# A graph network layer on one core: weights in pieces, slots decoded inside the projection, and last turns cut to the groups that can be needed

**Profiler page.** How to read it: one execution, slowest core, us unless ns; L and a number is a source line. 1 busy time by engine, 2 the same in 40 slices (tenths; PEclk the granted TensorE clock), 3 DMA queues, 4 the chain that set the end, 5 groups by cost and what they waited for, 6 DMA issues and landing times. The chain is left out here.

```text
span 7653.5 us, 106718 instructions
## 1 busy us (share of the span) xinstructions
PE 5373.7 (70%) x19514; PEld 3464.7 (45%) x19514; DVE 4414.1 (58%) x12206; ACT 2447.1 (32%) x7784; POOL 5089.6 (67%) x5387
## 2 busy tenths in 40 slices
PE   7999777777777777665656566776666666666664
PEld 3443444444444444443434344444555555555553
DVE  8871777777433333554555544336666666666667
ACT  2333111111111111000000000005666666666666
POOL 0000777777777776777777777774777777777774
PEclk9999999999999998777777777668999999999998
DMA  4445444444444445555555553332333333333333
GB/s 158 153 168 189 138 147 147 146 147 146 149 149 157 152 152 162 152 147 150 145 149 148 148 138 113 111 111 83 106 105 106 106 106 106 106 106 105 106 106 101
DMA packets 431691, 1017.25 MB, mean 133 GB/s; under 512 B 161112, under 2 KB 227032, under 8 KB 406405
## 3 DMA queue, kind: packets, MB, share of 16 engines
q0 software_dynamic: 255552, 698.40, 32.7%
q1 hardware_dynamic: 119266, 187.63, 7.3%
q10 hardware_dynamic: 56800, 130.45, 4.8%
HBM read 791.00 MB, written 225.08 MB: 133 GB/s over the span
## 5 line engine op out<-in xcount | busy, mean ns | idle before, releaser
L1025 POOL DMA_INDIRECT gathered_f<-table_f,index x1716 | 1640.1, 956 | 705.6 <-issue 485.3
L1820 POOL DMA_INDIRECT gathered_z<-z_table,index x1824 | 1729.6, 948 | 563.8 <-issue 459.4
L1422 POOL DMA_INDIRECT gathered_b<-table_b,index x1716 | 1629.5, 950 | 551.5 <-issue 475.0
L1565 PE MATMUL ps_sum_b<-gathered_b,match_b 128*128 128x257 f32 x3432 | 1310.1, 530 | 804.8 <-DMA gathered_b<-table_b,index 568.3
L1565 PEld LDWEIGHTS ps_sum_b<-gathered_b,match_b 128*128 128x128 f32 x3432 | 819.2, 258 | 1282.3 <-issue 653.8
L1208 PE MATMUL ps_sum_f<-gathered_f,match_f 128*128 128x257 f32 x3432 | 975.9, 414 | 564.7 <-DMA gathered_f<-table_f,index 510.5
L1959 PE MATMUL ps_o<-gathered_z,probT 128*128 128x258 f32 x3648 | 1026.8, 430 | 389.3 <-ACT probT L1861 389.3
L1208 PEld LDWEIGHTS ps_sum_f<-gathered_f,match_f 128*128 128x128 f32 x3432 | 639.5, 199 | 952.0 <-DMA gathered_f<-table_f,index 521.2
L1475 DVE TENSOR_TENSOR acc_b<-acc_b,ps_sum_b 128x257 f32 x858 | 362.9, 423 | 1123.3 <-PE ps_sum_b L1565 1100.5
L1959 PEld LDWEIGHTS ps_o<-gathered_z,probT 128*128 128x128 f32 x3648 | 723.9, 208 | 591.8 <-issue 334.9
L1086 DVE TENSOR_TENSOR acc_f<-acc_f,ps_sum_f 128x257 f32 x858 | 362.7, 423 | 975.7 <-PE ps_sum_f L1208 955.5
(11 more groups left out here) (270 smaller groups left out, 5948.1 us busy)
## 6 DMA issues: line engine op xcount, KB each, us to landing
table_f<-acc_b ACTq DMA_DIRECT2D x98, 1024.0 KB, 4.2
table_b<-acc_b SPq DMA_DIRECT2D x98, 1024.0 KB, 4.6
feat_b<-in_edge_attr_dram SPq DMA_DIRECT2D x66, 781.2 KB
gathered_z<-z_table,index POOLq DMA_INDIRECT x1824
gathered_f<-table_f,index POOLq DMA_INDIRECT x1716
gathered_b<-table_b,index POOLq DMA_INDIRECT x1716
slots_sb_a<-sorted_f SPq DMA_DIRECT2D x456, 8.0 KB
z_table<-z_row SPq DMA_DIRECT2D x49, 129.0 KB, 2.1
```

Of the source, the lines that this page charges most:

```text
L1025: pool.indirect_dma_start(gathered[:, q, u, 0:D], None, rows_of_f, bass.IndirectOffsetOnAxis(ap=index[:, q, u:u + 1], axis=0)).then_inc(la ...
L1422: pool.indirect_dma_start(gathered[:, q, u, 0:D], None, rows_of_b, bass.IndirectOffsetOnAxis(ap=index[:, q, u:u + 1], axis=0)).then_inc(la ...
L1565: last = nc.tensor.matmul(ps_sum[:, q % SUM_BANKS, 0:COUNT + 1], match[:, q, u, :], gathered[:, q, u, 0:COUNT + 1], start=(u == 0), stop=( ...
L1820: pool.indirect_dma_start(gathered[:, q, u, 0:DENOM + 1], None, z_table.ap(), bass.IndirectOffsetOnAxis(ap=index[:, q, u:u + 1], axis=0)). ...
```

**Starting point.**

| what | us |
|---|---|
| time, median of 3 runs | 7656.06 |
| time of the profiled execution | 7655.27 |
| its span | 7653.5 |
| first matmul of the projection | starts 46.60 |
| first gather of the forward pass | starts 771.09 |
| first gather of the backward pass | starts 3035.23 |
| last gather of the backward pass | starts 5193.44 |
| first work after the barrier behind it | starts 5200.92 |
| last gather of the attention | starts 7582.42 |
| PE busy in `ps_table` (392 blocks) | 759.8 |
| PE busy in `ps_sum_f` (858 groups) | 975.9 |

**Computes.**

```python
# x: 6250 x 256, edges sorted by dst, 16 relations, edge_attr: 206250 x 64
def _typed_pass(feat, W, bias, src_idx, dst_idx, etypes, norm_per_edge, n):
    proj = jnp.einsum('ni,rio->rno', feat, W)
    m = proj[etypes, src_idx] + bias
    m = m * norm_per_edge[:, None]
    return segment_sum(m, dst_idx, num_segments=n)
...
m_forward = _typed_pass(feat, Wf, forward_bias, src, dst, etypes, norm_f, n)
m_backward = _typed_pass(feat, Wb, backward_bias, dst, src, etypes, norm_b, n)
s = feat @ loop_weight
h = s + s + self_bias + m_forward + m_backward      # then layernorm(x + h)
...
z = x @ W.T
e = leaky_relu(z[src] @ a_src + z[dst] @ a_dst + edge_attr @ a_e, 0.2)
alpha = exp(e - segment_max(e)[dst]) / segment_sum(...)[dst]
out = layernorm(x + segment_sum(alpha[:, None] * z[src], dst))
```

**Change tried.** Stage one: x is loaded ahead of the weights, Wf comes in four pieces of four relations, each with a semaphore, and the first tile waits for a piece at every second block. The transposes that the slot decoding needs stand two pairs of tiles earlier in TensorE's order, and the stores of the owner tables move from ScalarE to SyncE. Forward pass: the last six Wb tiles are projected in the last four laps, two blocks in every three groups, and none is left for the turns behind the laps. Forward and backward pass: 8 groups follow the laps, not 12. Attention: 451 groups, not 456. For the backward pass the last row of `prepare` for the last-but-one tile moves behind the last `add`. Some rings of semaphores in the attention become single ones.

```diff
+    LAST = (E + NT * (SIZE_M - 1)) // SIZE_M - LAPS * STRIP      # 8
+    FILLED = (E + NT * (SIZE - 1)) // SIZE                       # 451
...
+                sp.wait_ge(owner_made, 1)
+                for table, columns, here in ((owner_b, GC_M, owner_i[0]), (owner_m, GC_M, owner_i[1]), (owner_a, GC, owner_i[2]),
+                                             (start_a, GC, start_i), (first_a, GC, first)):
+                    sp.dma_start(table.ap().rearrange("(p c) -> p c", c=columns), here[:, :]).then_inc(owner_stored, 16)
...
-                pe.wait_ge(w_landed, 16 * KC)
-                project(0, 0, 0)
+                await_x(0, 0, 0)
+                for g in range(2 * BLOCKS):
+                    if g % 2 == 0:
+                        pe.wait_ge(w_piece[g // 2], 16 * KC)
+                    project_block(0, 0, g)
...
-                with pe.Fori(COUNT_AT + 1, PAIRS) as pair:
+                with pe.Fori(COUNT_AT + 1, PAIRS - 2) as pair:
                     project(0, pair, 0)
                     project(0, pair, 1)
-                project(0, PAIRS, 0)
 
                 pe.wait_ge(rows_masked, 1)
...
                 last.then_inc(rows_turned, 1)
+                with pe.Fori(PAIRS - 2, PAIRS) as pair:
+                    project(0, pair, 0)
+                    project(0, pair, 1)
+                project(0, PAIRS, 0)
...
-                for k in range(KC):
-                    act.dma_start(w_rel[:, k, :, :], Wf[:, k * P:(k + 1) * P, :].rearrange("r i o -> i r o"))\
-                        .then_inc(w_landed, 16)
...
                 load_x(0, 0)
+                for piece in range(len(w_piece)):
+                    some = slice(piece * (R // 4), (piece + 1) * (R // 4))
+                    for k in range(KC):
+                        act.dma_start(w_rel[:, k, some, :], Wf[some, k * P:(k + 1) * P, :].rearrange("r i o -> i r o"))\
+                            .then_inc(w_piece[piece], 16)
...
-                act.wait_ge(owner_made, 1)
-                for table, columns, here in ((owner_b, GC_M, owner_i[0]), (owner_m, GC_M, owner_i[1]), (owner_a, GC, owner_i[2]),
...
+                FULL_LAP = LAPS - 4
...
+                    if fixed and lap >= FULL_LAP:
+                        b = (lap - FULL_LAP) * (STRIP // 3 * 2) + m // 3 * 2 + m % 3
+                        return (FULL_LAP + b // (2 * BLOCKS), b % (2 * BLOCKS)) if m % 3 < 2 else None
...
                     def rest():
-                        for m in range(2 * RING):
+                        for m in range(LAST):
                             sum_group(LAPS * LAP + m // RING, m % RING)
-                            for g in tail_blocks(m):
-                                project_block(LAPS + g // (2 * BLOCKS), g % (2 * BLOCKS))
...
-                            if m in (3, 5, 7, 9):
+                            if m in (3, 5, 7):
                                 prepare(LAPS, (m - 3) // 2)
-                        add(LAPS * LAP + 1, RING - 1)
+                        add(LAPS * LAP + 1, LAST - 1 - RING)
...
+                        prepare(LAPS, 3)
                         for k in range(4):
                             prepare(LAPS + 1, k)
...
+                    for i in range((TURNS - 1) * RING, FILLED):
+                        gather(TURNS - 1, i % RING)
```

More of the change, by code:

```diff
@@ L112, in gnn, with landed_before @@
     assert CW * SUPERS == EC and SUBS * SUB == CW and SUPERS % 2 == 0 and SORT_LAPS + 3 < LAPS
+    LAST = (E + NT * (SIZE_M - 1)) // SIZE_M - LAPS * STRIP
+    FILLED = (E + NT * (SIZE - 1)) // SIZE
+    def landed_before(passes, q):
+        return passes * 16 * GROUP_M * (TURNS_M if q < LAST - RING else TURNS_M - 1)
+    assert RING < LAST <= 2 * RING and (TURNS - 1) * RING < FILLED <= TURNS * RING
     assert TURNS_M == LAPS * LAP + 2 and NT == LAPS + 2 and STRIP == 2 * SUBS * LAP
@@ L170, in gnn @@
         w_landed = sem("w_landed")
+        w_piece = [sem("w_piece0"), sem("w_piece1"), sem("w_piece2"), sem("w_piece3")]
         def in_register(eng, value):
@@ L846, in _ @@
                     act.wait_ge(proj_stored[half], NT * 16)
-                act.wait_ge(owner_made, 1)
-                for table, columns, here in ((owner_b, GC_M, owner_i[0]), (owner_m, GC_M, owner_i[1]), (owner_a, GC, owner_i[2]),
-                                             (start_a, GC, start_i), (first_a, GC, first)):
-                    act.dma_start(table.ap().rearrange("(p c) -> p c", c=columns), here[:, :]).then_inc(owner_stored, 16)
         def batches_of(first, last=()):
@@ L935, in laps @@
                         one_lap(lap, False)
-                    with eng.Fori(SORT_LAPS + 3, LAPS) as lap:
+                    with eng.Fori(SORT_LAPS + 3, FULL_LAP) as lap:
+                        one_lap(lap, False)
+                    for lap in range(FULL_LAP, LAPS):
                         one_lap(lap, False)
@@ L944, in block_at, with block_of @@
                     return m // 2 if m % 2 and m < 4 * BLOCKS else None
-                def tail_blocks(m):
-                    return range(4 * BLOCKS * m // (2 * RING), 4 * BLOCKS * (m + 1) // (2 * RING))
+                FULL_LAP = LAPS - 4
+                assert (NT - FULL_LAP) * 2 * BLOCKS == (LAPS - FULL_LAP) * (STRIP // 3) * 2
+                def block_of(lap, m):
+                    fixed = isinstance(lap, int)
+                    if m < 0:
+                        if fixed and lap == 0:
+                            return None
+                        lap, m = lap - 1, m + STRIP
+                        fixed = isinstance(lap, int)
+                    if fixed and lap >= FULL_LAP:
+                        b = (lap - FULL_LAP) * (STRIP // 3 * 2) + m // 3 * 2 + m % 3
+                        return (FULL_LAP + b // (2 * BLOCKS), b % (2 * BLOCKS)) if m % 3 < 2 else None
+                    g = block_at(m, fixed and lap == 0)
+                    return None if g is None else (lap, g)
                 @block.sync
@@ L993, in one_lap @@
                             stage(lap * LAP + m // RING, m % RING)
[L994 to L999, removed]
+                            there = block_of(lap, m - RING)
+                            if there is not None:
+                                copy_block(*there)
                     def rest():
-                        for m in range(2 * RING):
+                        for m in range(LAST):
                             stage(LAPS * LAP + m // RING, m % RING)
[L1004 to L1011, removed]
-                            for g in tail_blocks(m):
-                                copy_block(LAPS + g // (2 * BLOCKS), g % (2 * BLOCKS))
+                            there = block_of(LAPS, m - RING) if m < RING else None
+                            if there is not None:
+                                copy_block(*there)
+                        act.wait_ge(staged[(LAST - 1) % RING], TURNS_M)
+                        for q in range(LAST - RING, RING):
+                            act.sem_inc(staged[q], 1)
                     laps(act, one_lap, rest)
@@ L1055, in _ @@
                     for q in range(RING):
-                        pool.wait_ge(landed[q], LANDED_BEFORE[1])
+                        pool.wait_ge(landed[q], landed_before(1, q))
                 @block.vector
@@ L1192, in rest @@
                                 add(LAPS * LAP + (m // RING - 1), RING - 1)
-                        add(LAPS * LAP + 1, RING - 1)
+                        add(LAPS * LAP + 1, LAST - 1 - RING)
+                        dve.wait_ge(added[LAST - 1 - RING], TURNS_M + 1)
+                        for q in range(LAST - RING, RING):
+                            dve.sem_inc(matched[q], 1)
+                            dve.sem_inc(added[q], 1)
                     laps(dve, one_lap, rest)
@@ L1216, in project_block @@
                             if fixed and t == 0:
-                                pe.wait_ge(w_landed, 32 * KC)
+                                pe.wait_ge(w_landed, 16 * KC)
                             pe.wait_ge(x_ready, t * 16 + 16)
@@ L1250, in one_lap @@
                             sum_group(lap * LAP + m // RING, m % RING)
-                            g = block_at(m, isinstance(lap, int) and lap == 0)
-                            if g is not None:
-                                project_block(lap, g)
+                            there = block_of(lap, m)
+                            if there is not None:
+                                project_block(*there)
                             if sorts and m % 3 == 2:
@@ L1266, in rest @@
                     def rest():
-                        for m in range(2 * RING):
+                        for m in range(LAST):
                             sum_group(LAPS * LAP + m // RING, m % RING)
-                            for g in tail_blocks(m):
-                                project_block(LAPS + g // (2 * BLOCKS), g % (2 * BLOCKS))
+                        pe.wait_ge(summed[LAST - 1 - RING], TURNS_M + 1)
```

(69 more changed lines are left out.)

5 lines of the change are left out of this document (2 added, 3 removed).

**Estimate beforehand.** Stage one was taken as bound by TensorE's projection, the three passes by POOL's gather issue rate, with serial stretches at barriers. Start and stage one 12, forward 29, backward 6, attention 25, less 2, made 70 us: 7586 us, range 7574 to 7604.

**After the run.** The edit saved 0.98% of the run time.

| | before, us | after, us |
|---|---|---|
| median | 7655.85 (4 runs, 7653.02 to 7661.83) | 7581.23 (4 runs, 7578.41 to 7582.41) |
| span of the profiled execution | 7653.5 | 7580.2 |
| start to first forward gather | 771.09 | 756.14 |
| first to last forward gather | 2236.36 | 2226.75 |
| last forward to first backward gather | 27.78 | 7.79 |

The ratio is 0.9902 (95% interval 0.989 to 0.9915). The seven stretches, cut at starts of instructions that both traces have, differ by -14.95, -9.61, -19.99, -9.84, +5.83, -24.43 and -0.31 us: together -73.30, which is the difference of the spans.

A forecast was written before the change was run, and what follows sets the result against it.

The forecast's parts named there:

- The early start: Start of stage one: first tile begins well ahead of 46.60 us, but all beyond 2.7 us is waited away at edge counts.
- The step that missed: End of stage one: with decoding inside the projection, the barrier hangs on the last table stores; 9.6 us saved, 12.3 with start.
- The end of the forward pass: Last forward to first backward gather: 27.8 us falls to about 9 without 16 projection blocks and their stores, 19 saved.
- The rival: Last four forward laps at lower clock: some 80 us each instead of 45, adding 140, near 7726; slower given 0.03.
- The allowance of 2 us for slips: Last four forward laps: TensorE needs 43.8 us where POOL needs 45.3, so 2 us is set against the gain.
- The backward pass: Backward pass: four groups of two gathers fewer save 10 us, less about 4 for work behind the last sum: 6.
- The attention: Attention: five groups of four gathers fewer, 20 x 1.26 = 25 us saved.
- 29: Forward pass: 19 us at its end plus 10 us for four groups of two gathers fewer.

**Why the prediction was right, and where a step missed.**

The kernel took 7581.2 us, 74.6 less, where 7586 was forecast with 7574 to 7604. The main cause is twofold. 36 gathers are no longer made in passes whose pace the gathers set, and the three stretches in which gathers run are 43.9 us shorter (9.61, 9.84 and 24.43). And work that stood in line at two barriers is gone: 19.99 us at the end of the forward pass, and 14.95 ahead of its first gather, the head start included. Of this 5.83 us came back at the end of the backward pass. The largest single stretch is the attention, 24.43 us. The next is the one from the last forward to the first backward gather: 27.78 us before, 7.79 after, and 31.78 with the last two tiles projected behind the laps again (7607.9 us).

- **The early start was forecast to be waited away at the edge counts but for 2.7 us; the wait came, and 1.5 us were left.** The first matmul moved from 46.60 to 29.53 us, TensorE then waited 6.70 us for the edge counts and ran their products at a granted clock of 0.50, and the next block came 1.5 us earlier than before. With the weights loaded whole again the kernel took 7583.1 us, which is hardly a difference: in three kernels with the changed stage one the first gather started at 754.50, 755.97 and 756.14. With the counts taken up one pair of tiles later it took 7569.5, and the first forward gather moved from 756.14 to 746.29. What was not foreseen is the price of the idleness: the count products with their neighbours took 6.57 us (263.46 to 270.03) instead of 3.25, so 3.3 us of a 4.8 us lead went. VectorE's counts also started 2.3 us earlier (31.75 instead of 34.02), which raised the lead from the expected 2.7 to 4.8 us.

- **The step that missed is what held the barrier at the end of stage one.** It was read as: the decoding ends at 764.13, take it away and the barrier hangs on the table stores, 9.6 us, with the start 12.3. The edge gave 14.95 us. With the transposes that the decoding needs put back at the end and the stores of the small owner tables left early, the first gather came at 762.60; with these owner stores put back on ScalarE and the decoding left early, at 772.24, later than the 771.09 of before. So the decoding was the second thing in line, and the five small owner stores behind the Wb load were the last: moving the decoding alone would have gained nothing here. The forecast came near because the change moves both, and that is luck. The trace of before had it in the wait of SyncE's queue, which ended with the fifth of these stores.

  The size too can be followed. With the weights loaded whole, so without the head start, the first gather came at 757.89: the two moves gave 13.2 us, not 9.6. ScalarE's last issue ahead of the barrier then ended at 755.98, 8.15 us ahead of 764.13; in the kernel before it ended at 754.43, and the transposes, now ahead of the last tiles, push the end of the projection back. The gather followed it by 1.9 us, where in the kernel before it came 6.96 us behind the decoding; the other 5.05 us are there. The start gave less than forecast and this edge more, and the sum hid both.

  The Trainium skill, "DMA: Bandwidth & Descriptors", section "Anatomy of one DMA — SWDGE (gpsimd) path", puts the fixed cost of a DMA near 2.0 us, for DMAs issued by GpSimd. In the kernel after, where SyncE issues them near 580 us, the `owner_b` store landed in 2.0 us and the `first_a` store, in the middle of seven gathers, in 11.7, off the path; before, issued by ScalarE behind 4 MB of weights, the five took 6.6 to 11.8 us. There the measurement decides. In its section "Latency and other measured facts" the page says that the access latency of HBM rises from 0.2 us on average to 2 us at high load. These stores rise the same way but by more, 4.6 to 9.8 us over the 2.0, and no run here separates load from queueing.

- **The end of the forward pass was forecast at 19 us and gave 20.0**, by comparison with the backward barrier, where nothing was left. Moving the blocks into the laps cost no pace: from the first to the last forward gather the time fell by 9.61 us for eight gathers fewer, where 10 was forecast. The rival, that four laps of 43.8 us of TensorE work in 45.3 us of gathers would fall to the lower clock, did not happen. In the 200 us from 2780 on PE was busy for 166.9 us at 0.97 of full clock, against 150.8 us at 0.93 in the 200 us from 2800 on before: with more work the granted clock was higher, not lower. The allowance of 2 us for slips was not needed.

```profile
2780.00:2980.00 200.00, 166.91 (x516) 98.72 (x516) 67.49 (x241) 44.91 (x126) 151.34 (x160) 0.97 0.55 178
```

  The columns of this stretch of the kernel after are length, busy time and instructions of PE, PE's weight load, DVE, ACT and POOL, granted clock, DMA share and GB/s.

- **The backward pass was forecast at 10 - 4 and gave 9.84 - 5.83.** The serial stretch that moved behind the last sum (a row of VectorE, the load of x, its product, four rows) was seen, and undersized by 1.8 us: the load to product stretch alone is 2.7 us (5145.83 to 5148.54), and the product took 2.08 us at a granted clock of 0.50 instead of 1.03 us. With twelve groups and the old place of that row the stretch was back at 7.93 us, and both passes 10.3 to 10.9 us longer: 7598.6 us.

- **The attention was forecast at 25 us and gave 24.43**, 20 gathers of 1.26 us fewer. From its first to its last gather the time fell from 2283.9 to 2258.6 us. This is read from the two traces; no run put these groups back alone, and the semaphores that the change merges there were not tried by themselves.

By its terms the sum was 12.3 + 29 + 6 + 25 - 2 = 70; measured 15.0 + 29.6 + 4.0 + 24.4, and 0.3 at the very end, is 73.3.

**What to carry to other kernels.**

A head start is worth only what the next meeting of two engines lets through: find that meeting and move it with the start, or the lead turns into idleness and, on TensorE, into work at half clock. At a barrier list everything that is still open, small stores of the waiting queue too, and not only the longest compute chain: moving what is not the last gives nothing (first gather at 772.24 instead of 771.09), and moving the last gives only what lies between it and the next in line. Work that a stage's slack can hold belongs inside the stage, and padding rounds cost their full share of the engine that sets the pace.

**What the runs showed of the hardware.**

- After a wait of 6.70 us TensorE came back at 1.2 GHz (granted 0.50): six matmuls in 5.47 us instead of 2.82, a factor of 1.94. The Trainium skill, "TensorE: Matmul & The Clock Gate", section "Back-to-back issue gap", gives the gap of an isolated matmul as N / 1.2 ns and N / 2.4 + 2.5 ns for N columns at the two levels, a factor just below 2 for 512 columns. The factor agrees; the size does not: the six, of 512 float32 columns, came 0.88 us apart (264.77 to 270.03) and 0.44 us apart at full clock (268.91 to 271.57 with the weights loaded whole), about twice the formulas, and there the measurement decides.
- A 2 KB store took 7.4 us to land, issued by ScalarE behind a load of 4 MB, and the issue of the first of the five (3.5 KB) alone held ScalarE's queue for 5.74 us; issued early by SyncE that issue took 0.36 us.
- What ScalarE loads first moved what SyncE loads: with Wf in eight DMAs behind x, VectorE's first input, issued by SyncE, was there 2.3 us earlier (31.75 us instead of 34.02, and 33.96 with the weights loaded whole again). Whether the order or the size of the pieces did it was not told apart.
